# Second-layer attention heads: products fourteen steps after the scores, the transposed product ahead of the pieces and made three times in steps without projections

## The chip, the cores and the metric

The program runs on the 8 NeuronCores of one Trainium2 chip. Each core computes 4 of the 32 batch elements and, besides them, batch element 0, from which one decision (which blocks of keys and queries may be seen) is taken that all elements of the second layer need. No core speaks to another. Each core has a TensorE (PE, matmuls), a VectorE (DVE), a ScalarE (ACT), a GpSimd (POOL) and a SyncE (SP, which here only issues transfers). The metric is the device time of the slowest core, in microseconds (us).

## What is computed

Two transformer layers on x of 32 x 256 x 256, with 16 heads of 16 features. The reference, cut to what matters:

```
# layer 0: self-attention with an additive mask, a gated context, a feed-forward part
t1  = LN(x);  x = x + attn(t1, q k^T / 4 + (1-mask)*-1e9) @ Wo
x   = x + ctx @ Wg;  x = x + relu(LN(x) @ W1) @ W2
# layer 1: block-sparse causal self-attention, cross-attention, a feed-forward part
keep = sigmoid(router(mean of keys of batch element 0 by blocks of 64)) > 0.5
x = x + attn(LN(x), scores/16; not allowed -> -1e9; future -> -inf) @ Wsa
x = x + cross_attn(LN(x), ctx) @ Wca
x = x + relu(LN(x) @ W1) @ W2
```

## The kernel before, in words

**Attentions and heads.** A core runs 13 attentions one after the other (`ATTENTIONS`): five of the first layer (a=0), then four block-sparse ones (a=1) and four cross-attentions (a=2), mixed. Each has 16 heads, so heads are numbered 0 to 207. Heads from 80 on (`FIRST_DIRECT`) belong to the second layer and are called direct.

**Steps.** Everything is laid out in steps (slots), -10 to 234. In step s, TensorE makes the scores of head s (two products, tile `SC`). What else belongs to head j comes some steps later, by the table `LAGS` (first number: first layer, second: direct heads). For a direct head before the change:

- scores, and their minimum over keys on VectorE (tile `nmin`), in step j.
- By fours (`GROUP`), the minima are split in three bf16 parts on GpSimd (`min_split`, j+1 for the last head of the four), turned by TensorE (`min_turn`, j+2), copied by VectorE to `min_rows` (`min_copy`, j+3) and moved by a transfer of SP's queue (`put_min`) into the last rows of the stacked queries `QS`.
- turn, step j+8: the scores are computed a second time, transposed and with the minimum taken off by those rows (tile `PT`, function `scores_turned`: two products, with two more for the mask where a=1).
- exps, step j+9: ScalarE writes the exponential twice, as f16 (`PH`) and as f32 (`PR`).
- low, step j+9: what f16 dropped (`PL` = `PR` - `PH`), on GpSimd for the heads in `LOW_ON_POOL` (77 of 128), on VectorE for the rest.
- products, step j+10: TensorE multiplies `PH` and `PL` with the values (tile `AV`); sums and outputs in j+11.

`PT` and `SC` have two buffers, `PH` and `PL` three, `PR` three. The functions `exps` and `low_half` of head j wait for the products of head j-3 (`av_done`), `turned_free` for the exponentials of head j-2, scores for the minimum of head j-2.

**Pieces.** Between the heads stand the pieces of the other work, at steps that `schedule()` gives from `OFFSETS`, `BUILD_SHIFT` and `AFTER_SHIFT`: stats and norm (layer norm), tr (transpose), q0/qk0 and q1/qk1 (queries and keys of eight heads each), v, tro and out (output projection), up and down (feed-forward). A projection piece has 12 matmuls of 256 columns (q0 and qk0 have 12 together, so have q1 and qk1). After q0/qk0 the result goes through ScalarE (`parts`, L734), VectorE (`rest`, L944) and GpSimd (L604 and L606), and then SP issues twelve transfers (`stack_pairs`, L515 and L516) that stack the parts in `QS` and `KS`. Those have three buffers of eight heads: a load waits until the eight heads that used the buffer have been turned.

**Order.** Each engine runs its own list in order. TensorE's order in a step is scores, pieces, turn, products (`TENSOR_ORDER`). ScalarE's is exponentials, then pieces; VectorE's is sums, `min_copy`, minimum, low, pieces; GpSimd's is `min_split`, outputs, pieces, and low last. SP's list is sorted by planned step.

I call sixteen steps (one attention's scores) a round. A round is without feed-forward work where no up or down piece lies in it.

## Time and profile before

| what | us |
|---|---|
| median of 3 runs (622.42 to 623.99) | 623.98 |
| the profiled execution's own time | 627.74 |
| its span on the slowest core (core 1) | 625.9 |
| spans of the eight cores | 612.0 to 625.9 |
| TensorE busy | 484.2 |
| VectorE busy | 440.3 |
| ScalarE busy | 353.1 |
| GpSimd busy | 305.6 |

Head 80's scores start at 260.1 us, head 207's at 570.2 us, the last products at 595.2 us. Each row of the views by stretch gives an engine's busy time in that stretch and the clock granted to TensorE as a share of full speed (0.50 is 1.2 GHz, 1.00 is 2.4 GHz). In the view of waits, a row is an engine and the line that waited, what it waited for, the total, how often, and the longest. In the timeline a row is a start, a duration, the instruction, and in brackets how long its engine had sat idle and for whom.

### The profile page before, as it was taken

Reading aid. Unit: us, or ns where it says so; the run is one execution under the profiler, and the core shown is the slowest. Engines: PE = TensorE matmul, PEld = TensorE weight load, DVE = VectorE, ACT = ScalarE, POOL = GpSimd, SP = SyncE. Lnnn points to the kernel's source line nnn. Section 1 sums busy time; section 2 is a strip of 40 time slices with the busy share of each in tenths; the row PEclk is TensorE's granted clock in tenths of the full one; section 3 lists DMA queues with packets and bytes.
Section 4 is the critical chain, followed back from the end, with each engine's and each line's share of the span. In section 5 each row is a group of like instructions: output and inputs, shape, how many; then the busy total and the mean of one; then the engine's idle time right before and its main releaser. Section 6 shows DMA issues by size and latency. Waiting matters only on the chain.

```text
span 625.9 us, 13212 instructions; the slowest of 8 cores (612.0 to 625.9 us)
## 1 busy us (share of the span) xinstructions
PE 484.2 (77%) x4569; PEld 432.4 (69%) x4569; DVE 440.3 (70%) x1281; ACT 353.1 (56%) x761; POOL 305.6 (49%) x453
## 2 busy tenths in 40 slices
PE   3759977996977997988876678667689677777857
PEld 3659866996976887887765566546578456565847
DVE  6869989688878888776567577575767665666332
ACT  2437876784765776735545444553465563575703
POOL 2433315335323542455748566574766665576610
PEclk9957579898889898998988686876898867797968
DMA  7698903201302213010213021220300302100000
GB/s 201 124 170 163 185 27 82 73 14 52 91 0 52 70 27 85 10 52 2 53 36 86 3 69 36 69 53 22 82 19 23 107 11 52 52 2 19 2 17 18
DMA packets 56866, 36.09 MB, mean 58 GB/s; under 512 B 6880, under 2 KB 52960, under 8 KB 56800
## 3 DMA queue, kind: packets, MB, share of 16 engines
q1 hardware_dynamic: 52624, 27.64, 17.9%
q10 hardware_dynamic: 4176, 7.60, 5.5%
q8 instruction: 37, 0.61, 0.4%
q14 instruction: 29, 0.24, 0.1%
HBM read 13.53 MB, written 1.05 MB: 23 GB/s over the span
## 4 chain that ended last, share of the span: by engine, by line
PE 43%; DVE 18%; POOL 11%; issue 9%; SPq 8%; ACT 5%; DMA 5%; DVEq 0%; POOLq 0%; ACTq 0%; PEldq 0%
PE T L1066 8%; PE T L1068 7%; PE T L1067 7%; PE SC L1097 4%; SPq L515 4%; PE PT L1108 4%; PE AV L1160 4%; PE T L1184 4%; SPq L516 4%; DVE xhat L909 4%; POOL PL L663 3%; DVE PL L882 3%; DMA QS<-min_rows 2%; DVE PR L847 2%; PE PT L1128 2%
## 5 line engine op out<-in xcount | busy, mean ns | idle before, releaser
L1160 PE MATMUL AV<-V,PH 128*128 128x49 bf16 x768 | 76.3, 197 | 53.8 <-POOL PL L663 47.5
L1160 PEld LDWEIGHTS AV<-V,PH 128*128 128x128 f16 x768 | 61.8, 104 | 66.4 <-POOL PL L663 52.0
L705 ACT ACTIVATE PH<-PT 128x512 f16<-128x512 f32 (+1 forms) x128 | 69.6, 544 | 65.2 <-PE PT L1128 64.6
L1097 PE MATMUL SC<-KS,QS 96*128 96x256 bf16 (+1 forms) x416 | 89.2, 302 | 8.0 <-DMA KS<-parts 8.0
L663 POOL TENSOR_TENSOR PL<-PR,PH 128x384 f16<-128x384 f32 (+1 forms) x77 | 81.1, 1059 | 12.3 <-ACT PR L708 12.2
L1066 PE MATMUL T<-XH,WH 128*128 128x256 f32 x232 | 78.6, 339 | 3.2 <-DVE XL L915 1.5
L1160 PE MATMUL AV<-V,PL 128*128 128x49 bf16 x768 | 74.1, 194 | 0.0
L713 ACT ACTIVATE PR<-PR,nmax 128x256 f32<-128x256 f32 x160 | 72.2, 503 | 2.2 <-DVE nmax L847 1.9
L1067 PE MATMUL T<-XL,WH 128*128 128x256 f32 x232 | 71.4, 308 | 0.0
L1068 PE MATMUL T<-XH,WL 128*128 128x256 f32 x232 | 70.8, 305 | 0.0
L847 DVE CUSTOM_DVE_ANT_0 PR<-SC,mask_add 128x256 f32<-128x256 f32 x160 | 60.7, 416 | 13.9 <-PE SC L1097 13.6
L708 ACT ACTIVATE PR<-PT 128x512 f32<-128x512 f32 (+1 forms) x128 | 70.0, 547 | 0.0
L620 POOL TENSOR_TENSOR hl<-hf,hh 128x512 fp32r<-128x512 f32 x32 | 41.1, 1285 | 57.2 <-ACT hh L763 57.2
L1128 PE MATMUL PT<-QS,KS 99*128 99x256 bf16 (+1 forms) x256 | 59.5, 302 | 8.5 <-DMA QS<-min_rows 7.9
L725 ACT ACTIVATE XH<-T 128x512 fp32r<-128x512 f32 x36 | 21.5, 598 | 70.4 <-PE T L1184 70.4
L1108 PE MATMUL PT<-ident,PR 128*128 128x128 f32 x320 | 58.0, 312 | 3.1 <-DVE PL L882 2.5
L604 POOL CAST parts<-rest 128x512 bf16<-128x512 f32 x26 | 16.7, 643 | 88.6 <-DVE rest L944 88.6
L882 DVE TENSOR_TENSOR PL<-PT,PH 128x512 f16<-128x512 f32 x80 | 54.8, 686 | 5.6 <-ACT PH L696 5.5
L1160 PEld LDWEIGHTS AV<-V,PL 128*128 128x128 f16 x768 | 56.9, 105 | 2.6
L832 DVE TENSOR_REDUCE nmin<-SC 128x2 f32<-128x512 f32 x64 | 43.3, 681 | 21.7 <-PE SC L1097 21.6
L696 ACT ACTIVATE PH<-PT 128x512 f16<-128x512 f32 x80 | 47.3, 592 | 19.8 <-PE PT L1108 19.3
L882 DVE TENSOR_TENSOR PL<-PR,PH 128x512 f16<-128x512 f32 (+1 forms) x51 | 43.9, 861 | 17.0 <-ACT PR L708 17.0
(151 smaller groups left out, 1459.9 us busy)
## 6 DMA issues: line engine op xcount, KB each, us to landing
QS<-parts SPq DMA_DIRECT2D x156, 64.0 KB, 2.8
KS<-parts SPq DMA_DIRECT2D x156, 64.0 KB, 2.7
X<-weights ACTq DMA_DIRECT2D x17, 256.0 KB, 5.1
ctx_tok<-ctx_in SPq DMA_DIRECT2D x9, 256.0 KB, 3.4
spare<-weights ACTq DMA_DIRECT2D x6, 256.0 KB, 4.7
hf<-weights ACTq DMA_DIRECT2D x6, 256.0 KB, 4.4
X<-x SPq DMA_DIRECT2D x5, 256.0 KB, 5.3
mask_add<-mask SPq DMA_DIRECT2D x5, 256.0 KB, 2.7
```

The source lines that it names most:

```text
L663: pool.tensor_tensor(PL[j % RING_T][:, at, :], turned_probs(j), PH[j % RING_T][:, at, :], ALU.subtract).then_inc(sem("p_low_pool"), 1)
L708: act.activation(turned_probs(j), PT[j % 2][:, at, :], ACT.Exp, scale=-1.0).then_inc(sem("exp_done"), 1)
L713: ins = act.activation(probs, probs, ACT.Exp, bias=nmax[:, j % RING_P, qt:qt + 1], scale=-1.0)
L847: ins = dve.tensor_tensor_reduce(out=PR[:, j % RING_P, qt, :], in0=SC[j % 2][:, qt, :], in1=mask_add[b % 2][:, qt, :], scale=1.0, scalar=3 ...
L882: dve.tensor_tensor(PL[j % RING_T][:, at, :], source, PH[j % RING_T][:, at, :], ALU.subtract).then_inc(sem("p_low"), 1)
L1066: pe.matmul(out, sh, mh, start=first, stop=False, skip_group_check=not lone)
L1067: pe.matmul(out, sh, ml, start=False, stop=False, skip_group_check=not lone)
L1068: return pe.matmul(out, sl, mh, start=False, stop=last, skip_group_check=not lone)
L1097: ins = pe.matmul(SC[j % 2][:, qt, 0:n], QS[r][0:ROWS, h8, qt * P:(qt + 1) * P], KS[r][0:ROWS, h8, 0:n], start=True, stop=True)
L1108: ins = pe.transpose(PT[j % 2][:, block_of(0, kc, qt), :], PR[:, j % RING_P, qt, kc * P:(kc + 1) * P], ident[:, :])
L1128: ins = pe.matmul(into, KS[r][:, h8, kc * P:(kc + 1) * P], QS[r][:, h8, q0:S], start=a != 1, stop=True)
L1160: ins = pe.matmul(AV[:, qt * GROUP + h % GROUP, :], half[j % RING_T][:, block_of(a, kc, qt), :], V[g % 2][:, kc, h, :], start=(kc == 0 and ...
```

## The change

- `LAGS` for direct heads: turn 8 to 11, exps and low 9 to 12, products 10 to 14, sums and outputs 11 to 15. Before, products came one step after exps and low and two after turn; now two and three. The program gets 4 steps more (up to 238).
- `AFTER_SHIFT` for the second layer 6 to 10, so tro, out and the feed-forward pieces start four steps later.
- Building an attention's inputs (`LATE_BUILD`): q0/qk0 stay eight steps ahead of its first scores (for the first two second-layer attentions they move from 14 to 8 steps ahead). q1 and qk1 stand together four steps ahead (before, q1 four and qk1 three), and v comes last, one step ahead (before, six).
- `TENSOR_ORDER`: from step 91 on, scores, turn, pieces, products.
- `repeats(slot)`: in a step with no q, v, out, up or down piece, `scores_turned` makes its products three times over, each time writing the same `PT`. That holds for 76 of the 128 direct heads: 39 with a=1 (four products each) and 37 with a=2 (two products each).
- `put_min` moves from SP's list to the end of ScalarE's step; its transfer is issued on ScalarE's queue, behind a wait for `min_copied`.
- The planner puts 73 instead of 77 heads' low half on GpSimd.

```diff
-LAGS = dict(scores=(0, 0), minimum=(0, 0), exps=(1, 9), turn=(2, 8), high=(3, None), low=(3, 9), products=(4, 10),
-            sums=(5, 11), outputs=(5, 11), min_split=(None, 1), min_turn=(None, 2), min_copy=(None, 3))
+LAGS = dict(scores=(0, 0), minimum=(0, 0), exps=(1, 12), turn=(2, 11), high=(3, None), low=(3, 12), products=(4, 14),
+            sums=(5, 15), outputs=(5, 15), min_split=(None, 1), min_turn=(None, 2), min_copy=(None, 3))
...
+LATE_BUILD = dict(build=4, norm=1, tr=2, q0=4, qk0=4, q1=8, qk1=8, v=11)
-BUILD_SHIFT = [8, 0, 0, 2, 0, 0, 0, 6, 6, 6, 6, 6, 6]
-AFTER_SHIFT = [0, 0, 0, 0, 0, 6, 6, 6, 6, 6, 6, 6, 6]
+BUILD_SHIFT = [8, 0, 0, 2, 0, 0, 0, 0, 0, 0, 0, 0, 0]
+AFTER_SHIFT = [0, 0, 0, 0, 0, 10, 10, 10, 10, 10, 10, 10, 10]
...
+BUSY_PIECES = ("q", "v", "out", "up", "down")
+def repeats(slot):
+    return 1 if any(p[0].startswith(BUSY_PIECES) for p in pieces_at(slot)) else 3
...
+            def put_min(j):
+                if j % GROUP != GROUP - 1:
+                    return
+                n = (j - FIRST_DIRECT) // GROUP
+                act.wait_ge(sem("min_copied"), n + 1)
+                r, h8 = j // HH % 3, j % HH - GROUP + 1
+                act.dma_start(QS[r][ROWS:STACK, h8:h8 + GROUP, :].rearrange("p h (t q) -> p (h t) q", q=P),
+                              min_rows[:, :]).then_inc(min_known(j)[0], 16)
-            stream([("high", high), ("exps", exps)], [], piece)
+            stream([("high", high), ("exps", exps)], [("min_copy", put_min)], piece)
...
-                for kc in range(KC):
+                for _ in range(repeats(j + lag("turn", j))):
+                    for kc in range(KC):
```

TensorE in step 145, which has no projection. `SC`: scores, `PT`: transposed scores, `min_parts`: the minima being turned, `AV`: products with the values. Before:

```order
L1097 MATMUL SC1<-KS0,QS0 128x256
L1128 MATMUL PT1<-QS2,KS2 128x256 x2
L1142 MATMUL AV<-ident_b,min_parts1 24x128
L1160 MATMUL AV<-V0,PH0 128x49
L1160 MATMUL AV<-V0,PL0 128x49
```

and after the change:

```order
L1104 MATMUL SC1<-KS0,QS0 128x256
L1136 MATMUL PT0<-QS1,KS1 128x256 x6
L1151 MATMUL AV<-ident_b,min_parts1 24x128
L1169 MATMUL AV<-V0,PH2 128x49
L1169 MATMUL AV<-V0,PL2 128x49
```

The two transposed products have become six, and the heads that they and the products with the values belong to are others (137 and 135 before, 134 and 131 now).

TensorE at step 152, which has the projections q0 and qk0 of a cross-attention (`XH`, `CH` with weights `WH`, into `T2`). Before, the turn stands behind them:

```order
L1066 MATMUL T2<-CH,WH 128x256
L1067 MATMUL T2<-CL,WH 128x256
L1068 MATMUL T2<-CH,WL 128x256
L1127 MATMUL PT0<-mask_turned,ident_b 128x256
L1128 MATMUL PT0<-QS0,KS0 128x256
```

and after the change ahead of them:

```order
L1104 MATMUL SC0<-KS1,QS1 128x256
L1136 MATMUL PT1<-QS2,KS2 128x256 x2
L1073 MATMUL T2<-XH1,WH 128x256
L1074 MATMUL T2<-XL1,WH 128x256
L1075 MATMUL T2<-XH1,WL 128x256
```

The turn now follows the scores directly, and the projections stand between it and the products with the values.

ScalarE at step 134, with its new transfer between an attention's transposed rows (`XH`) and the next exponentials, after the change:

```order
L705 ACTIVATE PR<-PT0 128x384
L732 ACTIVATE XH1<-T2 128x512
L720 DMA QS1<-min_rows 3x8x128
L702 ACTIVATE PH0<-PT1 128x384
L705 ACTIVATE PR<-PT1 128x384
```

There are 32 such transfers; before, they stood in SP's list, here between a context load and the loads of a half:

```order
L498 DMA ctx_tok<-ctx_in 128x2x256
L530 DMA QS2<-min_rows 3x8x128
L515 DMA QS1<-parts1 16x8x256
L516 DMA KS1<-parts1 16x8x256
```

They are gone from there.

## Rows read from the trace of the kernel before

**Rows 1.** The page: busy time, share of the span and instructions by engine.
```profile
PE 484.2 (77%) x4569; PEld 432.4 (69%) x4569; DVE 440.3 (70%) x1281; ACT 353.1 (56%) x761; POOL 305.6 (49%) x453
```

**Rows 2.** The view by stretch (us, busy and count by engine, clock, DMA), by rounds.
```profile
307.00:343.10 36.10, 25.26 (x271) 21.50 (x269) 23.78 (x96) 16.11 (x40) 22.56 (x41) 0.87 0.20 53
343.10:380.40 37.30, 26.91 (x259) 22.15 (x257) 23.95 (x85) 17.85 (x42) 22.26 (x41) 0.76 0.18 47
380.40:417.50 37.10, 27.22 (x255) 21.27 (x254) 24.44 (x60) 19.15 (x41) 23.93 (x40) 0.75 0.18 48
417.50:461.00 43.50, 31.30 (x292) 26.63 (x289) 27.53 (x92) 19.71 (x44) 25.44 (x43) 0.71 0.18 47
461.00:501.80 40.80, 31.74 (x332) 26.83 (x329) 29.49 (x53) 24.03 (x50) 27.10 (x43) 0.91 0.20 53
501.80:546.10 44.30, 31.66 (x289) 25.88 (x286) 28.07 (x56) 21.79 (x44) 27.26 (x43) 0.74 0.15 38
546.10:570.20 24.10, 20.43 (x229) 17.89 (x225) 15.00 (x29) 16.05 (x32) 15.62 (x25) 0.93 0.04 12
570.20:595.20 25.00, 19.03 (x205) 16.72 (x201) 12.14 (x20) 16.46 (x33) 15.83 (x18) 0.86 0.01 2
```

**Rows 3.** The view of waits over the whole span, TensorE's largest.
```profile
PE AV L1160 <- POOL PL L663: 47.5, 29, 4.5
...
PE PT L1128 <- DMA QS<-min_rows: 7.9, 4, 3.1
...
PE PT L1127 <- DMA QS<-min_rows: 6.8, 6, 2.1
```

**Rows 4.** Timeline of TensorE, steps without pieces while the clock is half.
```profile
498.92 0.60 PE L1097 MATMUL SC<-KS,QS 96*128 96x256 bf16 x2
499.32 0.64 PE L1128 MATMUL PT<-QS,KS 99*128 99x256 bf16 x2
500.30 0.60 PE L1097 MATMUL SC<-KS,QS 96*128 96x256 bf16 x2
```

**Rows 5.** The same at full clock.
```profile
409.53 0.38 PE L1097 MATMUL SC<-KS,QS 96*128 96x256 bf16 x2
409.75 0.38 PE L1128 MATMUL PT<-QS,KS 99*128 99x256 bf16 x2
409.97 0.19 PE L1160 MATMUL AV<-V,PH 128*128 128x49 bf16 x1
...
410.17 0.33 PE L1097 MATMUL SC<-KS,QS 96*128 96x128 bf16 x2
```

**Rows 6.** By stretch: eight steps from q0/qk0 on, and six steps with few pieces.
```profile
426.90:452.10 25.20, 15.82 (x158) 14.27 (x156) 15.79 (x56) 10.26 (x24) 15.14 (x25) 0.77 0.22 58
...
498.90:510.80 11.90, 10.05 (x87) 6.63 (x85) 9.31 (x22) 6.54 (x13) 7.47 (x13) 0.50 0.11 30
```

**Rows 7.** Timeline of all engines behind the projections q0/qk0 of step 152.
```profile
429.44 0.28 PE L1068 MATMUL T<-CH,WL 128*128 128x256 f32 x1
...
433.63 1.15 POOL L663 TENSOR_TENSOR PL<-PR,PH 128x512 f16<-128x512 f32 x1
...
434.84 0.23 PE L1160 MATMUL AV<-V,PH 128*128 128x49 bf16 x1 [3.90 <-POOL PL L663]
```

**Rows 8.** Timeline of SP's queue, the loads of one half.
```profile
433.70 0.61 SPq L515 DMA_DIRECT2D QS<-parts  x1
...
438.75 0.74 SPq L530 DMA_DIRECT2D QS<-min_rows  x1
...
441.39 1.24 SPq L516 DMA_DIRECT2D KS<-parts  x1
```

**Rows 9.** The page's transfers (KB each, median us to landing), and issue times on two queues.
```profile
KS<-parts SPq DMA_DIRECT2D x156, 64.0 KB, 2.7
...
L530 SPq DMA_DIRECT2D QS<-min_rows x32: 698/747/862, 279.5 to 579.1; - x32
...
L675 ACTq DMA_DIRECT2D spare<-weights x6: 334/335/427, 0.7 to 68.0; - x6
```

More of the change, by code:

```diff
@@ L94, in heads_at @@
     return [j for j in range(HEADS) if lag(step, j) is not None and j + lag(step, j) == slot]
-def batches_at(step, slot):
-    return [j // GROUP for j in heads_at(step, slot) if j % GROUP == GROUP - 1]
 FFN_OF = {"ffn0": 0, "ffn1": 1}
@@ L124, in unit_slot @@
     return FIRST_UNITS[n] if n < len(FIRST_UNITS) else UNIT_START + int((n - len(FIRST_UNITS)) * UNIT_SLOTS)
-TENSOR_ORDER = ["scores", "pieces", "turn", "products"]
+TENSOR_ORDER = (["scores", "pieces", "turn", "products"], ["scores", "turn", "pieces", "products"])
 ROUTER = ("rsums", "rkeys", "rmeans", "rhidden", "rscores", "rmask", "rturn")
@@ L149, in schedule @@
         n = (0, 2, 3)[a]
-        first = start - H + o["build"] + BUILD_SHIFT[g]
+        late = {**o, **LATE_BUILD} if a else o
+        first = start - H + late["build"] + BUILD_SHIFT[g]
         if a == 1:
@@ L159, in schedule @@
         add(first, f"build{a}", b, (0, f"stats{n}"), (o["norm"], f"norm{n}"), (o["tr"], f"tr{n}"), (o["q0"], "q0"),
-            (o["qk0"], "qk0"), (o["v"], "v"), (o["q1"], "q1"), (o["qk1"], "qk1"), (o["qk1"] + 1, f"row{n}"))
-        turned_at = first + o["qk1"] + 1
+            (o["qk0"], "qk0"), (late["v"], "v"), (late["q1"], "q1"), (late["qk1"], "qk1"), (late["qk1"] + 1, f"row{n}"))
+        turned_at = first + max(late["qk1"], late["v"]) + 1
         if a == 0:
@@ L522, in stack_slot @@
                 return max(slot + 1, last + lag("turn", last) if half >= 0 and direct(last) else slot)
-            def put_min(i):
-                n = i - FIRST_DIRECT // GROUP
-                sp.wait_ge(sem("min_copied"), n + 1)
-                half = i * GROUP // HH
-                r, h8 = half % 3, i * GROUP % HH
-                sp.dma_start(QS[r][ROWS:STACK, h8:h8 + GROUP, :].rearrange("p h (t q) -> p (h t) q", q=P),
-                             min_rows[:, :]).then_inc(sem(f"rows_in{i % 2}"), 16)
             def store(b):
@@ L550, in _ @@
                     plan += [(at + n, stack_pairs, (g, c, 2 * n)) for n in range(3)]
-            plan += [(slot, put_min, (i,)) for slot in range(FIRST_SLOT, LAST_SLOT + 1) for i in batches_at("min_copy", slot)]
             plan += [(slot + 1, store, (b,)) for slot, name, k, b in PIECES if name == "down3" and k == "ffn1"]
@@ L1121, in scores_turned @@
                 turned_free(pe, j)
-                for kc in range(KC):
-                    q0 = P if a == 1 and kc == 1 else 0
-                    n = S - q0
-                    into = PT[j % 2][:, :, :].rearrange("p g q -> p (g q)")[:, kc * S:kc * S + n]
-                    if a == 1:
-                        pe.matmul(into, ident_b[:, :], mask_turned[:, kc * S:kc * S + n], start=True, stop=False)
-                    ins = pe.matmul(into, KS[r][:, h8, kc * P:(kc + 1) * P], QS[r][:, h8, q0:S], start=a != 1, stop=True)
+                for _ in range(repeats(j + lag("turn", j))):
+                    for kc in range(KC):
+                        q0 = P if a == 1 and kc == 1 else 0
+                        n = S - q0
+                        into = PT[j % 2][:, :, :].rearrange("p g q -> p (g q)")[:, kc * S:kc * S + n]
+                        if a == 1:
+                            pe.matmul(into, ident_b[:, :], mask_turned[:, kc * S:kc * S + n], start=True, stop=False)
+                        ins = pe.matmul(into, KS[r][:, h8, kc * P:(kc + 1) * P], QS[r][:, h8, q0:S], start=a != 1,
+                                        stop=True)
                 ins.then_inc(sem("turned"), 1)
@@ L1276, in _ @@
             for slot in range(FIRST_SLOT, LAST_SLOT + 1):
-                for what in TENSOR_ORDER:
+                for what in TENSOR_ORDER[slot >= FIRST_DIRECT + lag("turn", FIRST_DIRECT)]:
                     if what == "pieces":
```

## The prediction

> **What bounds the kernel now.** I read the page first, for busy time by engine [rows 1]. TensorE is busy 77% of the span, VectorE 70%, ScalarE 56%, GpSimd 49%. None is full, so I went by stretch. In the second layer [rows 2] a round without feed-forward work takes 36.1, 37.3 and 37.1 us, while TensorE is busy 25 to 27 us, VectorE 24, GpSimd 22 to 24. The clock granted to TensorE is 0.76 and 0.75 on the mean in the last two, so it runs at half speed for half of the time (a share of 0.5 costs twice as much as it is short of 1). Rounds with feed-forward pieces take 43.5, 40.8 and 44.3 us.
>
> So two things hold a round up: TensorE waits, and when it works it often works at half clock. The view of waits names whom it waits for [rows 3]: the low half on GpSimd, 47.5 us in 29 waits of up to 4.5 and the transfer of the minima into `QS`, 7.9 + 6.8 = 14.7 us in 10 waits.
>
> The long waits for GpSimd all have one shape. After q0/qk0 the last projection starts at 429.44 and ends at 429.7. ScalarE, VectorE and GpSimd pass the result on, and GpSimd makes its low half only behind that piece, at 433.63. TensorE goes on at 434.84 [rows 7]. That chain is 5.1 us, and one step of TensorE's own work lay beside it, so it stood still for 3.9 us.
>
> **The change, part by part.** The first layer keeps its lags and repeats nothing; I leave its time as it is, and the launch outside of the span (627.7 - 625.9 = 1.8 us) too.
>
> *The minima.* Their transfer now has five steps instead of two before the turn asks for it. Steps take over 1 us, so all 14.7 us of this wait go. What is late next is the turn itself behind ScalarE, below.
>
> *One more step between low and products.* Each wait for GpSimd has one more step of TensorE's work ahead of it. A step without projections is 1.2 to 1.4 us (500.30 - 498.92 [rows 4]). With 29 waits, of which those under 1.3 us vanish and the rest lose about 1.3, some 27 of the 47.5 us go. That is if the cover is useful work. It is, since the same steps would have come later.
>
> *The clock.* From one head to the next a step without pieces takes 410.17 - 409.53 = 0.64 us of TensorE's time at full clock [rows 5], and about 1.2 at half. The first transposed pair takes 409.97 - 409.75 = 0.22 us at full clock; scores take 0.40 at half [rows 4], so a pair with the same columns does too. The repeats add two pairs, 0.43 us (0.80 at half), for 37 heads. For 39 heads with the mask (256 + 256 + 128 + 128 columns, one and a half times as much) they add 0.65 (1.2 at half). Sum: 37 x 0.43 + 39 x 0.65 = 41 us at full clock, 76 us at half.
>
> The repeats stand only in steps without projections. There VectorE is the slower one today: in 11.9 us of such steps it is busy 9.3 and GpSimd 7.5 [rows 6], which is about 1.5 us of VectorE per step against 0.64 of TensorE at full clock. With repeats TensorE needs 1.07 to 1.29 us in such a step, no more than VectorE or than TensorE itself at half clock now. If the clock then stays full, the 41 us lie beside VectorE's work, and the projections are all done at full clock. A projection piece of 12 matmuls costs 1.28 us less there, half of the 2.56 us it takes at half clock. Three or four pieces a round, about half of them at half clock now, give some 2.5 us a round.
>
> Does the clock stay full? In 498.9 to 510.8 it was 0.50 all through, while TensorE was busy 10.05 of 11.9 us [rows 6], so a busy engine with short pauses did not get it back. What ran were scores, one transposed pair, transposes, and products with 49 columns. The tripled pairs put 256-column matmuls in the place of pauses, as projections do. I take it that the clock is mostly full, with a few short losses behind the waits that stay.
>
> The Trainium skill, page "TensorE: Matmul & The Clock Gate", section "Why this matters for your kernels", advises against idle gaps between bursts of matmuls if the clock is to stay. In that stretch all pauses of TensorE together are 1.85 us of 11.9 [rows 6], and it was at half clock all the same, so the row doesn't bear out that gaps alone decide. Were it so, repeats would give no clock, and the sum would be the slower rival's below.
>
> *What is late next: the loads.* The turn holds a `QS` buffer three steps longer, so a half can be loaded during 6 steps instead of 9. A half takes SP from 433.70 to the start of the last load at 441.39, 7.7 us [rows 8]. Without the transfer of the minima between them (0.75) that is 6.9, and 2.7 to land [rows 9]: 9.7 us. So no six steps ahead of a change of half can take less than 9.7 + 0.3 = 10 us. Today such six take 11.9 [rows 6], so two pauses a round appear as soon as steps get shorter than 1.7 us. For the first half the load also begins only behind q0/qk0, which stand eight steps ahead: 433.7 - 426.9 (where step 152 begins) = 6.8 us, about 5.9 at full clock, and 9.7 more are 15.6 us for eight steps that take 25.2 there [rows 6]. A round can't take less than 15.6 + two steps (2.6) + 10.0 = 28.2 us.
>
> *What is late next: the chains.* Each of q0/qk0, q1/qk1 and v is still followed by up to 5.1 us (plus a step's start), now over two steps. For eight steps from q0/qk0 on: (1.7 + 5.3) for the first three, 1.1 for the next, (1.7 + 5.3) for three more, 1.9 for the one with v, together 17.0. Then 5.3 behind v, and 10 to 11 for the last six: 32.3 to 33.3 us. Not every chain ends in a low half on GpSimd, so I take 32 us, between 28.2 and 33.3 but nearer the chains, since these are measured waits and the floor needs all else to fit. Against 36.8, the mean of 36.1, 37.3 and 37.1, that is 4.8 less in each of three rounds: -14.5 us.
>
> *Rounds with feed-forward work.* 43.5 + 40.8 + 44.3 = 128.6 us. They hold ten up and down pieces now and eight afterwards. Those are 1.28 us each at full clock and fill pauses only in part. 3 x 32 + 8 x 1.28 + 3 for norms are 109.5: -19 us.
>
> *The end.* 24.1 + 25.0 us up to the last products get two pieces (2.6) and four more steps (3 to 4), and lose about 7 of waits and half clock [rows 2, 3]: +-0. The 30.7 us behind are a chain of norms and feed-forward pieces that nobody shortens. The entry to the second layer loses some 2 us of waits for the minima and gets 1 of repeats.
>
> *ScalarE.* The issue of a transfer takes 0.33 us of its queue with weights and 0.75 on SP's with the minima [rows 9]; four a round are 1.3 to 3.0 us. It also waits for `min_copied` with its next exponentials behind it, and TensorE's turn, now ahead of the pieces, waits for those. And exponentials of head j now wait for the products of j-3 one step earlier rather than two. From both sides: nothing, since ScalarE is busy only 18 of 37 us, or 3 us in each of seven rounds. I take +4 in all, near nothing, as the waits of the rows end at GpSimd, not at ScalarE.
>
> Sum: -14.5 - 19 - 1 + 4 = -30.5, say -31 us. Counted the other way: -14.7 for minima, -27 for GpSimd, -2.5 x 7 for projections are -59 and the loads, chains and ScalarE give half of it back. The profiled execution would be 627.7 - 31 = 597 us. The median of runs stands 3.7 below it, so 593.
>
> **Rivals.**
> 1. *Chains and loads decide*, as above: 585 to 601, 593.
> 2. *All fits.* Rounds fall to the floor of 28.2, the three with feed-forward work to about 33: another -11 and -10, 571. For it: no engine is busy more than 27 us in a round without feed-forward work. Against: two long chains a round stay.
> 3. *ScalarE becomes late.* It gives back 3 us or more in each of seven rounds, from the point where its list is behind TensorE's turn: 608 (602 to 621). For it: TensorE's turn lost the cover of the pieces. Against: no wait for ScalarE is among TensorE's largest now [rows 3].
> 4. *Slower: the clock stays half through the steps with repeats.* By the rows, half of the second layer's time is at half clock. Then more than three quarters of the repeats are paid there, 60 to 70 us, TensorE needs 2.0 to 2.5 us in a step without projections, and all that the waits give (14.7 + 27) is covered: 624 + 65 - 42 = 647 at worst, 635 if VectorE hides part. It turns from gain to loss when about two thirds of the 76 repeated steps run at half. For it: 11.9 us at half clock with TensorE 84% busy. Against: the round with most projections, 461.0 to 501.8, has a clock of 0.91 [rows 2], and the repeats are products of the same width. The page's advice on gaps stands behind this rival.
> 5. *It does what it says and nothing comes of it*, the chains ending last with the same period: 624.
>
> **How the numbers follow.** Chances: 0.52 for the first, 0.12 for the second, 0.22 for the third, 0.09 for the fourth, 0.05 for the fifth. A measurement of this kernel can tell some 0.3% from no change, 622.1 to 625.9. The range has to take in the first and most of the second and third: 576 to 616. Outside are the fourth and fifth and the far ends of two others, 0.2. Faster 0.86, within 0.3% 0.04, slower 0.10.
>
> **What would show it.** The granted clock in second-layer rounds at 0.9 or more; no wait for `min_rows`; waits for GpSimd's low half near 20 us instead of 47.5; rounds of 31 to 33 us and a new wait of scores for `KS<-parts` at a change of half. A clock below 0.8 there would show the fourth; waits of the turn for ScalarE of over 10 us the third; rounds of 29 us the second. The forecast is wrong above all if VectorE turns out to need more than 32 us a round with its own waits.

## The result, and the profile after

The changed kernel takes 616.12 us (median of four, 615.79 to 640.64) against 623.20 us for the kernel before (621.78 to 623.99): 7.1 us less, a ratio of 0.986 [0.981, 0.991]. The forecast was 31 us less. In the run of 640.64 us one half of the chip ran at a lower clock; it is not in the ratio. The profiled execution took 615.81 us, its slowest core (core 2) 614.0 us, against 627.74 and 625.9.

The page of the kernel after, first part, answers to [rows 1]:

```profile
PE 499.3 (81%) x5029; PEld 450.1 (73%) x5029; DVE 431.9 (70%) x1285; ACT 354.1 (58%) x761; POOL 305.4 (50%) x449
```

TensorE stood still for 625.9 - 484.2 = 141.7 us before and for 614.0 - 499.3 = 114.7 us now: 27.0 less. It was busy for 15.1 us more. 27.0 - 15.1 = 11.9 us is what the spans differ by. So more than half of what the pauses gave was spent on more busy time.

The 11.9 us are more than the 7.1 us of the medians, because the slowest core before (core 1, 625.9 us) stood 5.5 us above the next slowest (620.4). On the mean of its eight cores the span was 617.3 us before and 610.9 after, 6.4 less.

The view by stretch of the kernel after (columns as in [rows 2]: stretch and length; busy time and count of PE, PEld, DVE, ACT and POOL; clock; DMA share and GB/s): steps 80 to 100, three rounds without feed-forward work, three with it, the last scores, the last products, the end.

```profile
257.30:305.90 48.60, 40.77 (x385) 37.52 (x382) 33.08 (x124) 20.87 (x46) 25.62 (x40) 0.93 0.14 36
305.90:340.70 34.80, 29.80 (x360) 26.43 (x357) 23.37 (x97) 16.99 (x39) 21.17 (x40) 0.95 0.22 57
340.70:375.10 34.40, 29.54 (x357) 25.93 (x354) 23.00 (x86) 17.50 (x40) 22.11 (x40) 0.95 0.19 49
375.10:407.90 32.80, 27.58 (x324) 23.61 (x321) 24.29 (x59) 18.24 (x39) 23.07 (x39) 0.95 0.22 57
407.90:443.50 35.60, 28.24 (x344) 23.91 (x340) 24.40 (x88) 19.40 (x41) 23.19 (x38) 0.95 0.22 55
443.50:485.60 42.10, 36.95 (x389) 32.83 (x386) 30.24 (x58) 24.61 (x53) 30.89 (x46) 0.96 0.20 51
485.60:524.00 38.40, 30.52 (x310) 24.98 (x307) 24.30 (x50) 20.82 (x41) 24.56 (x40) 0.82 0.18 45
524.00:552.30 28.30, 22.83 (x245) 19.02 (x241) 17.63 (x34) 18.03 (x36) 18.40 (x28) 0.94 0.09 22
552.30:583.70 31.40, 26.32 (x291) 23.51 (x287) 13.96 (x25) 20.18 (x40) 18.63 (x23) 0.89 0.03 11
583.70:614.00 30.30, 19.02 (x134) 17.54 (x130) 8.60 (x17) 6.98 (x14) 3.51 (x5) 0.89 0.05 18
```

Against [rows 2], with the same steps:

| stretch | before | after | change | change, mean of eight cores | forecast |
|---|---|---|---|---|---|
| steps 80 to 100 | 46.9 | 48.6 | +1.7 | +1.5 | -1 |
| three rounds without feed-forward work | 110.5 | 102.0 | -8.5 | -6.1 | -14.5 |
| three rounds with it | 128.6 | 116.1 | -12.5 | -11.7 | -19 |
| step 196 to the last products | 49.1 | 59.7 | +10.6 | +10.9 | 0 |
| the end | 30.7 | 30.3 | -0.4 | 0.0 | 0 |

The stretches add up to -9.1 us from step 80 on; the first layer, which the change leaves alone, took 2.8 us less on this core. That part need be no effect of the change: among the cores of one execution the first layer differs by up to 6.9 us (253.2 to 260.1 before), and on the mean of eight cores it took 1.1 less. The rounds gave 21 us (17.8 on the mean of eight cores). Half of that or more was given back between step 196 and the last products. In the three plain rounds the pauses fell from 31.1 to 15.1 us (110.5 less 79.4 busy, then 102.0 less 86.9), while the busy time rose by 7.5 us although the clock went from about 0.8 to 0.95.

TensorE's waits of the kernel after, from 255 us on (total, times, longest), answer to [rows 3]:

```profile
PE T L1193 <- DVE xhat L916: 20.3, 10, 3.7
PE AV L1151 <- POOL min_parts L650: 12.5, 11, 2.2
PE AV L1169 <- POOL PL L660: 9.7, 5, 2.7
PE AV L1169 <- DVE min_rows L867: 5.8, 6, 1.3
PE PT L1136 <- ACT PR L705: 3.8, 8, 1.1
...
PE SC L1104 <- DMA KS<-parts: 0.5, 2, 0.3
```

The wait for the low half fell from 47.5 to 9.7 us, that for the transfer of the minima (14.7 us) is gone: 52.5 us together. In their place TensorE waits 12.5 us for `min_parts` (1.9 before), 20.3 for `xhat`, the normed rows (13.5 before, in the same part), and 5.8 for VectorE's `min_rows` (1.1 before). The rows of the kernel before, from 260 us on, are these:

```profile
PE T L1184 <- DVE xhat L909: 13.5, 10, 3.7
PE AV L1142 <- POOL min_parts L653: 1.9, 3, 0.9
PE AV L1160 <- DVE min_rows L860: 1.1, 2, 0.6
```

The first of the three, the wait for `min_parts`, was almost nothing before. The timeline of all engines of the kernel after, in step 161, shows it; v, the last projection piece, now stands one step ahead of head 160:

```profile
436.44 0.64 POOL L610 CAST V<-rest 128x512 bf16<-128x512 f32 x1 [0.93 <-DVE rest L943]
...
437.16 1.17 POOL L612 TENSOR_TENSOR V<-rest,V 128x512 bf16<-128x512 f32 x1
...
438.26 0.20 POOL L644 CAST min_parts<-nmin 128x8 bf16<-128x8 f32 x1
...
439.32 0.20 POOL L650 TENSOR_TENSOR min_parts<-min_rest,min_parts 128x8 bf16<-128x8 f32 x1
439.48 0.91 POOL L660 TENSOR_TENSOR PL<-PR,PH 128x384 f16<-128x384 f32 x1
...
439.58 0.23 PE L1151 MATMUL AV<-ident_b,min_parts 128*24 128x128 bf16 x1 [1.42 <-POOL min_parts L650]
```

GpSimd makes the two parts of V first (1.8 us), and the four small instructions that split the minima come behind. They end at 439.5, and TensorE, which turns the result one step after the split, stands still for 1.42 us. The products of the step are queued behind that turning.

### The profile page after: what moved, and what is told of

Same layout as the page of the kernel before. It is cut to its first block, busy times and chain, and to the rows that moved or that the text cites. A ratio compares the mean times of both kernels' runs of the same rounds, so it can differ in the third digit from the quotient of the medians.

```text
span 614.0 us, 14128 instructions; the slowest of 8 cores (605.3 to 614.0 us)
## 1 busy us (share of the span) xinstructions
PE 499.3 (81%) x5029; PEld 450.1 (73%) x5029; DVE 431.9 (70%) x1285; ACT 354.1 (58%) x761; POOL 305.4 (50%) x449
## 4 chain that ended last, share of the span: by engine, by line
PE 46%; DVE 22%; POOL 9%; issue 8%; ACT 7%; SPq 3%; DMA 3%; ACTq 0%; DVEq 0%; POOLq 0%; PEldq 0%
PE T L1073 8%; PE T L1074 8%; PE T L1075 8%; PE AV L1169 4%; PE SC L1104 4%; PE PT L1115 4%; PE PT L1136 4%; DVE xhat L916 4%; DVE PL L889 3%; PE T L1193 3%; DVE PR L854 3%; DVE rest L951 2%; DMA KS<-parts 2%; PE PT L1135 2%; SPq L522 2%
## 5 line engine op out<-in xcount | busy, mean ns | idle before, releaser
L1136 PE MATMUL PT<-QS,KS 99*128 99x256 bf16 (+1 forms) x560 | 100.4, 275 | 3.9 <-ACT PR L705 3.8
L1169 PE MATMUL AV<-V,PH 128*128 128x49 bf16 x768 | 72.5, 192 | 21.3 <-POOL PL L660 9.7
L1104 PE MATMUL SC<-KS,QS 96*128 96x256 bf16 (+1 forms) x416 | 83.1, 284 | 4.7 <-DMA KS<-parts 4.6
L660 POOL TENSOR_TENSOR PL<-PR,PH 128x512 f16<-128x512 f32 (+1 forms) x73 | 77.5, 1067 | 12.8 <-ACT PR L705 11.9
L1169 PEld LDWEIGHTS AV<-V,PH 128*128 128x128 f16 x768 | 57.0, 101 | 30.6 <-issue 19.3
L1169 PE MATMUL AV<-V,PL 128*128 128x49 bf16 x768 | 70.4, 189 | 0.0
L854 DVE CUSTOM_DVE_ANT_0 PR<-SC,mask_add 128x256 f32<-128x256 f32 x160 | 60.9, 417 | 11.1 <-PE SC L1104 8.6
L1136 PEld LDWEIGHTS PT<-QS,KS 99*128 99x128 bf16 x560 | 56.0, 104 | 15.3 <-ACT PR L705 6.7
L1135 PE MATMUL PT<-mask_turned,ident_b 128*128 128x256 bf16 (+1 forms) x284 | 59.5, 259 | 0.0
L693 ACT ACTIVATE PH<-PT 128x512 f16<-128x512 f32 x80 | 47.3, 592 | 16.5 <-PE PT L1115 16.1
L889 DVE TENSOR_TENSOR PL<-PR,PH 128x384 f16<-128x384 f32 (+1 forms) x55 | 42.4, 772 | 19.1 <-ACT PR L705 18.6
L1169 PEld LDWEIGHTS AV<-V,PL 128*128 128x128 f16 x768 | 53.2, 101 | 2.1
```

What stands on the lines that cost most here:

```text
L660: pool.tensor_tensor(PL[j % RING_T][:, at, :], turned_probs(j), PH[j % RING_T][:, at, :], ALU.subtract).then_inc(sem("p_low_pool"), 1)
L854: ins = dve.tensor_tensor_reduce(out=PR[:, j % RING_P, qt, :], in0=SC[j % 2][:, qt, :], in1=mask_add[b % 2][:, qt, :], scale=1.0, scalar=3 ...
L889: dve.tensor_tensor(PL[j % RING_T][:, at, :], source, PH[j % RING_T][:, at, :], ALU.subtract).then_inc(sem("p_low"), 1)
L1104: ins = pe.matmul(SC[j % 2][:, qt, 0:n], QS[r][0:ROWS, h8, qt * P:(qt + 1) * P], KS[r][0:ROWS, h8, 0:n], start=True, stop=True)
L1135: pe.matmul(into, ident_b[:, :], mask_turned[:, kc * S:kc * S + n], start=True, stop=False)
L1136: ins = pe.matmul(into, KS[r][:, h8, kc * P:(kc + 1) * P], QS[r][:, h8, q0:S], start=a != 1, stop=True)
```

## The experiments

Each edit is made in the changed kernel unless the text says otherwise. Ratios are to the kernel before on the same chip, with 95% intervals. Where two kernels were measured on different chips, a difference of their medians is good to about a microsecond or two: the median of the kernel before was 623.1 to 625.2 us on the four chips of the experiments.

One thing goes along with several edits. `low_on_pool()` deals the low halves out to GpSimd and VectorE from the steps of the pieces and of the low half, and `repeats` goes by the steps of the pieces. So an edit of such a step deals them out anew: 62 of the 128 heads change their engine in the run with low one step later (75 on GpSimd instead of 73), 25 where v stands one step later (76), 21 where the work behind an attention does (76), 7 where the transposes do (74), and 50 in the change itself (77 to 73 on GpSimd). The heads with repeats are 74 to 77 in these runs. The runs that change the repeats, the turn's place, the transfer or the split leave the dealing as it is.

**How many times the transposed product is made.** Once, in the changed kernel:

```diff
-    return 1 if any(p[0].startswith(BUSY_PIECES) for p in pieces_at(slot)) else 3
+    return 1
```

> The changed kernel with every transposed product made once. Theory A: the repeats lie on TensorE's path (in 332.3 to 366.6 us TensorE is now busy 29.8 of 34.4 us, 8.8 more at full clock than before); without them the half clock comes back and takes most of it again, and the loads of QS and KS end last: 608 to 618 us, mean clock 0.84 to 0.87, second-layer rounds of 32 to 36 us. Theory B: the repeats are what brought the gain, through the clock: 624 us or more. Theory C: they only cost, 41 us of them for nothing: 600 us or less.

622.51 us, 0.995 [0.992, 0.999], between what the two theories expected. Without repeats about 0.9% is lost, some 6 us. By stretch, its steps 100 to 148, and 196 to the last products:

```profile
307.90:343.80 35.90, 25.66 (x270) 21.49 (x267) 23.66 (x97) 16.39 (x39) 21.47 (x39) 0.86 0.21 56
343.80:382.10 38.30, 29.12 (x261) 24.42 (x259) 23.21 (x87) 16.82 (x40) 22.34 (x39) 0.73 0.16 43
382.10:415.20 33.10, 22.95 (x253) 18.09 (x251) 24.76 (x60) 18.39 (x40) 23.46 (x39) 0.91 0.21 56
...
529.30:558.20 28.90, 21.75 (x231) 18.09 (x228) 17.96 (x35) 18.42 (x37) 18.39 (x28) 0.88 0.10 26
558.20:590.20 32.00, 25.21 (x270) 22.64 (x265) 13.77 (x25) 20.04 (x40) 18.98 (x23) 0.84 0.03 10
...
sum 360.40, PE 266.46 PEld 226.70 DVE 224.25 ACT 181.52 POOL 213.00; mean PE 26.65 PEld 22.67 DVE 22.42 ACT 18.15 POOL 21.30
```

From step 80 on TensorE is busy 266.5 us of 360.4 here and 291.6 of 356.7 with the repeats. So 41 us of added matmuls (the prediction's working, at full clock) raise the busy time by 25.1 only. The other 16 I put down to the rest running at a higher clock (mean 0.88 on the eight cores here, 0.91 with the repeats). Pauses fall by 93.9 - 65.1 = 28.8 us. The net is 3.7 us.

The traces of these two kernels can be parted by kind of step, from step 100 to 195, on the mean of the eight cores. The 65 steps with repeats take 2.15 us with them and 1.96 without: 12 us more in all. The 31 steps with projections take 2.51 us against 3.00, with TensorE busy 2.47 of them against 2.90: 15 us less. So the repeats are paid for in their own steps and earn in the steps with projections.

Twice instead of three times:

```diff
-    return 1 if any(p[0].startswith(BUSY_PIECES) for p in pieces_at(slot)) else 3
+    return 1 if any(p[0].startswith(BUSY_PIECES) for p in pieces_at(slot)) else 2
```

> The changed kernel with two instead of three products in steps without projections. Theory A: the clock stays as high as with three (0.90), and half of the added work (some 20 us at full clock) goes, of which the waits that come up give back half: 604 to 611 us. Theory B (all three are needed for the clock): clock under 0.87 and 616 us or more.

617.81 us, 0.986 [0.980, 0.991]: the same as three, and not the 604 to 611 us expected. The clock is nearly as high as with three (0.89 to 0.91 on the cores, 0.91 to 0.92 with three), but the time gains nothing from half of the added matmuls being gone.

The repeats alone, in the kernel before:

```diff
+def repeats(slot):
+    return 1 if any(p[0].startswith(BUSY_PIECES) for p in pieces_at(slot)) else 3
...
+                for _ in range(repeats(j + lag("turn", j))):
```

> The kernel before, with its old lags and order, and only the repeats added (in steps without projections, by its own schedule). Theory A: clock up to about 0.9, but the repeats take at full clock what the half clock took, and the waits for GpSimd stay: 618 to 632 us. Theory B (the repeats bring the gain): 605 to 615 us.

630.31 us, 1.009 [1.006, 1.012]. By this kernel's own schedule the repeats hold for 66 heads instead of 76. The mean clock rises to 0.88 to 0.90 (0.84 to 0.87 before), TensorE still waits 38.8 us for the low half, and the kernel is slower. A higher clock bought with repeats is no gain here.

**The turn's place in the step.** Behind the pieces again:

```diff
-TENSOR_ORDER = (["scores", "pieces", "turn", "products"], ["scores", "turn", "pieces", "products"])
+TENSOR_ORDER = (["scores", "pieces", "turn", "products"], ["scores", "pieces", "turn", "products"])
```

> The changed kernel with the turn behind the pieces again, as it was before. Theory A: ScalarE waits for the products three heads back (67 us in 59 waits) and not for the turn, so nothing is lost, and TensorE's short waits for PR (3.8 us) go: 612 to 617 us. Theory B: the turn ahead of the pieces is what lets ScalarE start early: 620 us or more.

616.45 us, 0.985 [0.981, 0.990]. This part of the change is worth nothing that can be told.

**The second step between low and products.** Low one step later, so that one step is left:

```diff
-LAGS = dict(scores=(0, 0), minimum=(0, 0), exps=(1, 12), turn=(2, 11), high=(3, None), low=(3, 12), products=(4, 14),
+LAGS = dict(scores=(0, 0), minimum=(0, 0), exps=(1, 12), turn=(2, 11), high=(3, None), low=(3, 13), products=(4, 14),
```

> The changed kernel with the low half in step 13 instead of 12, so that again one step lies between it and the products, as before the change; turn, exponentials and products stay. If the second step there is what the change gained (theory H), the waits for PL on GpSimd come back (30 us or more, from 9.7) and the time is 622 us or more. If the other coupling points (split, sums) held the engines together anyway (theory D), it is 614 to 620 us.

632.63 us, 1.012 [1.008, 1.016], 16 us slower than the changed kernel. TensorE's waits and the three plain rounds:

```profile
PE AV L1169 <- POOL PL L660: 39.6, 25, 4.1
...
PE AV L1151 <- POOL min_parts L650: 5.6, 7, 1.8
```

```profile
306.20:342.40 36.20, 29.67 (x358) 26.40 (x355) 23.60 (x97) 17.02 (x39) 20.97 (x36) 0.95 0.21 55
342.40:379.00 36.60, 29.84 (x357) 26.09 (x354) 23.39 (x85) 17.61 (x40) 21.56 (x39) 0.95 0.18 46
379.00:413.30 34.30, 27.80 (x325) 23.59 (x322) 23.65 (x60) 18.73 (x39) 23.34 (x40) 0.95 0.23 59
```

The low half is waited for nearly as before the change. In these rounds the clock and TensorE's busy time are those of the changed kernel; only the pauses are longer. The new dealing doesn't explain it: for the 43 heads whose low half is on GpSimd in both kernels, the waits up to step 207 are 21 us here and 3 in the changed kernel (means of eight cores). How much of the 16 us the dealing adds isn't parted. Without the second step the change is no gain at all.

**The transfer of the minima.** Issued by SP again:

```diff
+            plan += [(slot, put_min, (j // GROUP,)) for slot in range(FIRST_SLOT, LAST_SLOT + 1)
+                     for j in heads_at("min_copy", slot) if j % GROUP == GROUP - 1]
...
-            stream([("high", high), ("exps", exps)], [("min_copy", put_min)], piece)
+            stream([("high", high), ("exps", exps)], [], piece)
```

> The changed kernel with the transfer of the minima in SP's list again, by its old place in it. If the three more steps alone removed the wait for min_rows (theory F), nothing changes: 614 to 618 us, and ScalarE is 32 issues shorter. If the move to ScalarE was needed, because SP's list waits for turned heads ahead of it (theory G), the wait for QS<-min_rows comes back, with the load of the next half later by 0.75 us: 620 us or more.

621.35 us, 0.994 [0.991, 0.997], 5 us slower than the changed kernel, but the two intervals touch, so that is likely and not settled. Waits of TensorE and of SP's queue:

```profile
PE SC L1115 <- DMA KS<-parts: 4.0, 4, 1.6
```

```profile
SPq L537 <- DVE min_rows L878: 43.4, 13, 9.5
```

TensorE doesn't wait for the transfer of the minima either way, so the longer lag alone removed that wait. But SP stands 43.4 us at `min_rows` with the loads of halves behind it, and scores wait 4.0 us for `KS` (0.5 in the changed kernel).

**The new wait for the minima's parts.** The split one step earlier, so that two steps lie between it and its use:

```diff
-            sums=(5, 15), outputs=(5, 15), min_split=(None, 1), min_turn=(None, 2), min_copy=(None, 3))
+            sums=(5, 15), outputs=(5, 15), min_split=(None, 0), min_turn=(None, 2), min_copy=(None, 3))
```

> The changed kernel with the minima split by GpSimd in the step of the last of their four heads instead of one later, so two steps lie between that and TensorE's min_turn. Theory D: the split is what still holds GpSimd within one step of TensorE, so the new wait of min_turn (12.5 us in 11 waits) goes to under 3 us and the time falls to 606 to 611 us. Theory E: VectorE holds the period as well, through the one bank of AV that its sums and min_copy must leave before the next four heads' products; the wait only moves to AV <- DVE and to norms: 613 to 618 us.

606.59 us, 0.974 [0.971, 0.976]: 9.5 us less than the changed kernel. Its waits from 255 us on, and its three plain rounds:

```profile
PE T L1193 <- DVE xhat L916: 21.8, 11, 3.7
PE AV L1169 <- POOL PL L660: 10.4, 6, 2.7
PE AV L1169 <- DVE min_rows L867: 5.9, 6, 1.3
```

```profile
307.50:340.60 33.10, 29.76 (x358) 26.43 (x355) 23.56 (x96) 16.89 (x39) 21.20 (x38) 0.95 0.21 56
340.60:373.90 33.30, 29.77 (x360) 26.48 (x357) 23.88 (x87) 17.70 (x41) 21.85 (x39) 0.95 0.20 51
373.90:404.80 30.90, 26.44 (x324) 22.17 (x321) 24.95 (x59) 18.01 (x38) 22.89 (x39) 1.00 0.24 62
```

The wait for `min_parts` (12.5 us) is gone, and the others are as they were, so most of what it cost comes out of the time.

The same edit in the kernel before:

```diff
-            sums=(5, 11), outputs=(5, 11), min_split=(None, 1), min_turn=(None, 2), min_copy=(None, 3))
+            sums=(5, 11), outputs=(5, 11), min_split=(None, 0), min_turn=(None, 2), min_copy=(None, 3))
```

> The kernel before, with only the minima split by GpSimd one step earlier. There min_turn waits 1.9 us for the split and the products wait 47.5 us for the low half, so the split is not late: 620 to 626 us (theory D: the split matters only once the low half is looser). Theory I (the earlier split helps in any case): 612 to 618 us.

626.45 us, 1.000 [0.997, 1.004]. There this wait was 1.9 us. It is the change that made it a bound. This edit and the one before it move nothing else, so the pair shows the cause.

The second way to part them is to put v's projection one step later, so that GpSimd splits first:

```diff
-LATE_BUILD = dict(build=4, norm=1, tr=2, q0=4, qk0=4, q1=8, qk1=8, v=11)
+LATE_BUILD = dict(build=4, norm=1, tr=2, q0=4, qk0=4, q1=8, qk1=8, v=12)
```

> The changed kernel with v one step later (twelve instead of eleven steps after stats), that is in the step of min_split and behind it instead of one ahead. Theory D: GpSimd reaches the split sooner, the waits of min_turn at the step after v (1.4 to 2.2 us, seven of them) go: 606 to 612 us. Theory E: the wait moves, 613 to 618 us.

610.19 us, 0.979 [0.976, 0.983]. The wait for `min_parts` is 1.2 us here, and the time is 6 us less than the changed kernel's, with intervals that overlap a little. The low halves are dealt out anew here (above), so this run alone would not show the cause.

**With that wait gone.** No repeats, split early:

```diff
+            sums=(5, 15), outputs=(5, 15), min_split=(None, 0), min_turn=(None, 2), min_copy=(None, 3))
...
+    return 1
```

> As e5, with every transposed product made once. If TensorE is not what ends last, the time is that of e5 within 4 us, and the waits are longer; if the repeats lie on the path once the coupling is looser (theory A), it is 5 us or more faster than e5; if the clock decides (theory B), 6 us or more slower. I expect 4 to 8 us slower, as e1 was slower than the changed kernel.

610.75 us, 0.979 [0.976, 0.983], 4 us more than with three repeats; the intervals just overlap. The turn now waits 14.9 us for ScalarE's `PR` (9.9 + 5.0) where it waits 4.1 + 0.6 with three (slowest cores): part of what the repeats fill is time in which ScalarE works.

Split early and the turn behind the pieces:

```diff
+            sums=(5, 15), outputs=(5, 15), min_split=(None, 0), min_turn=(None, 2), min_copy=(None, 3))
...
+TENSOR_ORDER = (["scores", "pieces", "turn", "products"], ["scores", "pieces", "turn", "products"])
```

> e5 with the turn behind the pieces, as before the change. As in e4, nothing changes in the median, or 1 to 2 us less, since the waits for PR (4.7 us) go: 603 to 608 us. If ScalarE needs the early turn once the coupling is looser: 611 us or more.

604.38 us, 0.967 [0.962, 0.972], not apart from the 606.59 by the intervals.

Split early and the transposes of the normed rows (`tr4`), with the up and down pieces behind them, one step later in the three inner feed-forward parts of the second layer (`later` is 1 there and 0 elsewhere; its definition is left out), since `xhat` is now the largest wait:

```diff
-                (o["tr1"], f"tr{n}"), (f["up0"], "up0"), (f["up1"], "up1"), (f["down0"], "down0"),
+                (o["tr1"] + later, f"tr{n}"), (f["up0"], "up0"), (f["up1"], "up1"), (f["down0"], "down0"),
```

> e5 with the transposes of the three inner feed-forward parts of the second layer one step later (and their up and down pieces too). TensorE waits for norms 2.1, 3.1 and 3.1 us there. Theory J: a step of other work then lies in those waits and they fall by 1.3 us each, 602 to 605 us. Theory K: the norm itself is late on VectorE and the chain only moves, or the end gets longer by the step: 606 to 609 us.

607.05 us, 0.971 [0.966, 0.976]: nothing, by the intervals. The waits of this kernel:

```profile
PE T L1196 <- DVE xhat L919: 16.6, 9, 3.7
PE AV L1172 <- POOL PL L663: 14.8, 10, 2.7
```

`xhat` gives 5.2 us and the low half takes 4.4 of them back. The wait moves.

Split early, turn behind, and v in its later place too:

```diff
+            sums=(5, 15), outputs=(5, 15), min_split=(None, 0), min_turn=(None, 2), min_copy=(None, 3))
...
+LATE_BUILD = dict(build=4, norm=1, tr=2, q0=4, qk0=4, q1=8, qk1=8, v=12)
...
+TENSOR_ORDER = (["scores", "pieces", "turn", "products"], ["scores", "pieces", "turn", "products"])
```

> e11 with v twelve steps after stats. With the split already early the step of v no longer matters: 602 to 607 us (theory D). If v's chain also held the low half: 601 us or less.

612.62 us, 0.979 [0.975, 0.982], 8 us slower than without the last edit, where 602 to 607 were expected. Both edits cure the same wait, so the second could bring nothing. For a part of the cost the trace points to the new dealing. Steps 164 to 180 take 43.1 us on the mean of the eight cores against 39.4, and TensorE's largest wait there (slowest core, 443.3 to 485.0 us) is

```profile
PE AV L1169 <- POOL PL L660: 3.6, 2, 2.3
```

while the kernel without the last edit has no such wait in these steps on any core. The longer of the two waits, 2.3 us in step 174, is for head 160, whose low half was on VectorE and is on GpSimd now. Besides, scores wait 4.9 us for `KS` in the whole second layer, 1.3 without the edit (means of eight cores). A run with v later and the old dealing was not made, so the shares stay open.

Split early, turn behind, and the work behind an attention 8 steps late instead of 10:

```diff
-AFTER_SHIFT = [0, 0, 0, 0, 0, 10, 10, 10, 10, 10, 10, 10, 10]
+AFTER_SHIFT = [0, 0, 0, 0, 0, 8, 8, 8, 8, 8, 8, 8, 8]
```

> e11 with what follows a second-layer attention (transpose of its outputs, projection, feed-forward part) two steps earlier, AFTER_SHIFT 8 instead of 10, so two steps ahead of the drain's end. Theory L (the four steps added at the end are part of what the looser lags cost, some 1.3 us each): 600 to 603 us. Theory M: the transposes then wait for GpSimd's outputs in each attention, 606 us or more.

637.29 us, 1.021 [1.017, 1.026], far above both expectations. A new wait appears, of `tro` for the outputs that it transposes:

```profile
PE T L1193 <- DVE xhat L916: 29.7, 12, 3.8
PE T L1193 <- POOL o_tok L629: 22.7, 8, 3.6
```

Counted from an attention's first scores, its last head's outputs come in step 30, and `tro` stands in step 30 here and in step 32 in the changed kernel. So the later place of this work, which lengthens the end of the kernel, belongs to the longer lags and can't be had back by these two steps; a shift of 9 was not tried.

**The best version.** Split early, turn behind the pieces, and two repeats:

```diff
+            sums=(5, 15), outputs=(5, 15), min_split=(None, 0), min_turn=(None, 2), min_copy=(None, 3))
...
+TENSOR_ORDER = (["scores", "pieces", "turn", "products"], ["scores", "pieces", "turn", "products"])
...
+    return 1 if any(p[0].startswith(BUSY_PIECES) for p in pieces_at(slot)) else 2
```

> e11 with two instead of three transposed products. If repeats lie on TensorE's path now that the coupling is looser (theory A), 600 to 603 us; if waits take their place as in e2, 603 to 607 us.

599.66 us, 0.960 [0.957, 0.963]: 24.6 us faster than the kernel before, 16.5 faster than the changed one. Its waits, its rounds of steps 100 to 148 and its sum from step 80 on:

```profile
PE T L1193 <- DVE xhat L916: 30.5, 11, 4.3
PE AV L1169 <- POOL PL L660: 12.5, 9, 2.9
PE AV L1169 <- DVE min_rows L867: 7.7, 7, 1.5
```

```profile
304.30:337.10 32.80, 27.08 (x314) 23.91 (x311) 24.42 (x98) 16.78 (x39) 21.85 (x39) 0.90 0.21 54
337.10:370.50 33.40, 25.53 (x311) 22.57 (x307) 24.89 (x88) 17.95 (x41) 22.08 (x39) 0.95 0.20 50
370.50:402.50 32.00, 25.20 (x289) 21.03 (x285) 24.50 (x60) 18.24 (x40) 22.81 (x39) 0.89 0.24 61
...
sum 339.20, PE 271.55 PEld 237.74 DVE 228.16 ACT 183.95 POOL 212.52; mean PE 27.15 PEld 23.77 DVE 22.82 ACT 18.40 POOL 21.25
```

TensorE is busy 20.0 us less than in the changed kernel from step 80 on (271.55 against 291.57), and 2.5 us more of pauses stay (67.7 against 65.1). The mean clock is 0.906 on this core and 0.908 on the other kernel's slowest. Against three repeats with the same other edits it is 0.960 to 0.967, and the two intervals only just overlap, so what the third repeat costs (nominally 4.7 us) is likely rather than settled.

## Why the prediction was right and wrong

**The waits that it named went: right.** *The minima*: 14.7 us forecast and gone. *One more step between low and products*: 27 of 47.5 us forecast, 37.8 gone, more than the arithmetic of 1.3 us a wait allows. The run with one step in place of two (+16 us) shows that the change gains nothing without this step. The new places of q1, qk1 and v, which came with the change, were never taken back, so what they are worth is open.

**"Each wait for GpSimd has one more step of TensorE's work ahead of it": the first step that failed.** It holds for the low half only. The minima's parts, also made by GpSimd and also waited for by TensorE, kept a distance of one step, and the late v put 1.8 us of other GpSimd work right ahead of them. The trace of before has only 1.9 us of waits there, and I didn't ask what else TensorE takes from GpSimd within a step. It cost 12.5 us of waits; moving the split gave 9.5 us of time. The same edit in the kernel before is worth nothing, so this is no old loss but one that the change made. Two terms of the sum failed beside it: the price of the repeats, and the end, put at nothing.

**The clock: it rose as forecast, the term's price was wrong.** The granted clock of the plain rounds is 0.95, as forecast (0.9 or more), and the rival of a clock that stays half is refuted. The higher clock gave about 16 us, near the 17.5 (2.5 x 7) of the forecast, and the steps with projections got 15 us shorter between steps 100 and 195. But "the 41 us lie beside VectorE's work" held for 28.8 us only; 12 were paid, so the net was 4 to 6 us. The forecast had TensorE need 1.07 to 1.29 us in a step with repeats, less than VectorE's 1.5. In the changed kernel it is busy 1.63 us in such a step and VectorE 1.56 (65 steps, means of eight cores). One part of the difference can be named: 16 of these steps hold transposes, which the forecast left out; there TensorE is busy 1.99 us, in the others 1.51. Neither engine fills the 2.15 us that such a step takes, so the rest is waits between them. Which of these end last was not followed. Two repeats in place of three nearly keep the clock and don't change the time of this kernel, so the price is not simply the length of the added matmuls.

The Trainium skill's page "TensorE: Matmul & The Clock Gate", section "Why this matters for your kernels", advises against idle gaps between bursts if throughput is not to drop. With fewer pauses the clock rose, from 0.73 to 0.95 in steps 116 to 132 (343.80:382.10 without repeats, 340.70:375.10 with them), and there the trace agrees. That gaps alone decide is not borne out by [rows 6], with 1.85 us of pauses in 11.9 at a clock of 0.50; and the repeats add matmuls as well as taking pauses away, which no run parts. The time follows the clock only in part: the run with low one step later has a clock of 0.95 in its plain rounds and is slower than the kernel before.

**The end: "+-0" was wrong, +10.6 us, as large a piece of what is missing as the split.** TensorE is busy 49.2 us there now against 39.5 before, 9.7 more. Without repeats it is 47.0 (21.75 and 25.21 in the rows of that run), so two more pieces and the heads of four more steps are 7.5 us, near the 6 that I had, and repeats add 2.2 of busy time. They don't add to the length: the stretch takes 60.9 us without them (28.90 + 32.00), and 58.3 with low one step later. In the best version it is 54.6, so the longer end stays there too. The 7 us that I set against them didn't come: pauses were 9.6 us and are 10.5. The low half's waits went, but at steps 196 and 212 the transposes wait 3.1 us each for `xhat`. A chain that had been hidden beside a long wait takes its place. In the whole second layer that wait grew from 13.5 to 20.3 us, and in the best version to 30.5 (slowest cores).

**The rounds.** 102.0 us for the three plain ones against 96 forecast, 116.1 for the others against 109.5. With the split moved the plain rounds are 33.1, 33.3 and 30.9 and add up to 97.3; on the mean of eight cores they are 96.3 and the others 109.9. So the totals of the chains' sum come out once the wait that it left out is gone. The single chains were not followed, and the price of the repeats, wrong as it was, sits inside these totals, so part of the agreement may be luck. *The loads*: the new wait of scores for `KS`, forecast as a sign, hardly came (0.5 us). They were just on time, and with the transfer of the minima back on SP that wait is 4.0 us.

**ScalarE.** +4 us forecast; TensorE waits 3.8 us for `PR`. The sign named for the rival built on it (608 us) was over 10 us, so it is refuted, although it lies nearest to the measured time. Where the +4 should show as time, nothing tells.

Put together: 31 us were forecast and 7 measured. From step 80 on the profiles of the slowest cores give -9.1 instead of -30.5: 2.7 us short in steps 80 to 100, 6 and 6.5 in the rounds, 10.6 in the end, less the 4 for ScalarE and 0.4 in the end. Three edits bring 16.5 us of the shortfall back: the split 9.5, the turn's place and the third repeat 7 together, of which neither is certain alone. Two small slips of the forecast bear on nothing: 3 x 32 + 8 x 1.28 + 3 is 109.2 and not 109.5, and 593 - 21 is 572 and not 571.

What stays open: how the 8 us that v's later place costs are shared between the new dealing and the loads, and what sets the 5 to 8 us of waits for `min_rows`. The turned minima and the products with the values share the tile `AV`, which couples TensorE to VectorE's copy; that was read from the code and not tried.

## What to carry to other kernels

When a lag between two engines is widened, list every other hand-over between the same two engines, the small ones too, and ask which of them keeps the old distance: here four small instructions that kept a distance of one step cost more than the whole change gained. Work that is added to keep an engine's clock up must be set against that engine's slack over a whole round and not within the steps it is put in, and its amount wants trying again after every other wait is removed. Time taken out of the middle by longer lags is in part given back at the end, where the pipeline empties that many steps later. And where a planner deals work out from the schedule, an edit of one step moves other work too: keep the dealing fixed, or say what moved.

## What the runs showed of the hardware that wasn't expected

The granted clock and the time came apart in both directions. Repeats in the kernel before raised the mean clock from between 0.84 and 0.87 to between 0.88 and 0.90, and the time by 0.9%. The best version runs at 0.89 to 0.91 on its cores in the profiled execution, no higher than the changed kernel (0.91 to 0.92), and is 16.5 us faster.
